# Mixing matrices between x's two halves, the loop's branch hint only in turns that go back, and the last stores on three queues

## The diff under test

Three edits. In the prologue SyncE issues x's first half, then its three mixing matrices, then x's second half and wq. In TensorE's loop the mark of the branch hint stands under a condition that holds in the turns that go back. In the last block the 64 stores are divided anew: SyncE has 36 of them, ScalarE 20 and GpSimd 8, by eighth of the output as `STORED_BY` lists them; GpSimd counts its own on a semaphore of its own.

```diff
-HELPED = range(4, 8)
+STORED_BY = {"sp": [range(BB)] * 2 + [range(0, 3)] * 4 + [range(0, 4)] * 2,
+             "act": [range(0)] * 2 + [range(3, 6)] * 4 + [range(4, 8)] * 2,
+             "pool": [range(0)] * 2 + [range(6, 8)] * 4 + [range(0)] * 2}
+BY_POOL = [16 * sum(len(bs) for bs in STORED_BY["pool"][h * 4:h * 4 + 4]) for h in range(2)]
@@ SyncE, prologue
-            def load_tokens(blk):
-
-                for h in range(2):
+            def load_tokens(blk, hs=range(2)):
+
+                for h in hs:
...
             sp.dma_start(idm[:, :], ids_mix).then_inc(ids_landed, 16)
-            load_tokens(0)
-            land(0, (0,))
+            load_tokens(0, (0,))
             sp.wait_ge(ids_landed, 16)
             load_mix(0, 1, MIX_BY["sp"])
+            load_tokens(0, (1,))
+            land(0, (0,))
             sp.dma_start(ida[:, :], ids_adapter).then_inc(const_landed, 16)
@@ SyncE, last block
-                        store(m, 1, m // HC, range(0, BB, 2 if m in HELPED else 1))
+                        store(m, 1, m // HC, STORED_BY["sp"][m])
@@ GpSimd, after the last block
+            k = Counts(pool, NBLK - 1, True)
+            pool.wait_ge(spans_ready, NBLK)
+            slot = {b: pool.value_load(slots[0:1, b:b + 1], min_val=0, max_val=BB - 1) for b in range(6, BB)}
+            for m in range(2, 6):
+                pool.wait_ge(drained[m % 2], k.use[m % 2] + (k.fuse[m % 2] + (5 * NC + m) // 2 + 2))
+                for b in STORED_BY["pool"][m]:
+                    pool.dma_start(out[NBLK - 1, :, m:m + 1, b * T:b * T + T],
+                                   xT[:, m:m + 1, bass.ds(slot[b] * T, T)]).then_inc(stored_by_pool, 16)
             for h in range(2):
-                pool.wait_ge(out_stored[h], 16 * BB * (NBLK - 1) + 16 * BB * HC)
+                pool.wait_ge(out_stored[h], 16 * BB * (NBLK - 1) + 16 * BB * HC - BY_POOL[h])
+            pool.wait_ge(stored_by_pool, sum(BY_POOL))
@@ TensorE, loop
                 experts(k)
-                again = pe.mark_branch_hint_location()
+                with pe.If(i < NBLK - 2):
+                    again = pe.mark_branch_hint_location()
@@ ScalarE, last block
-                                for b in range(1, BB, 2)}
+                                for b in range(3, BB)}
...
-                        for m in HELPED:
+                        for m in range(2, NC):
...
-                            for b in slot:
+                            for b in STORED_BY["act"][m]:
```

More of the change, by code:

```diff
@@ L275, in build @@
         const_landed = sem("const_landed")
-        ids_landed, mix_by_pool = sem("ids_landed"), sem("mix_by_pool")
+        ids_landed, mix_by_pool, stored_by_pool = sem("ids_landed"), sem("mix_by_pool"), sem("stored_by_pool")
         mix_zeroed = sem("mix_zeroed")
```

## The program it belongs to

```python
# x: (32, 64, 1024); ids_mix, ids_adapter: (32,)
W = cond_weights[ids_mix]                       
h = einsum('bct,bcd->bdt', x, W)                 # mixing
q, k, v = h @ Wq, h @ Wk, h @ Wv                 # 16 heads of 64, rotary on q and k
x = x + softmax(causal(q @ k.T) / 8) @ v @ Wo
y = einsum('bij,bkj->bik', x, adapter[ids_adapter])
g = softmax([y, ratio] @ gate_w + gate_b)        # ratio: mean |y| of late over early tokens
f = [tanh, gelu, silu]; e_n = f[n](y @ w1[n] + b1[n]) @ w2[n] + b2[n]
x = x + sum of the row's two best e_n, weighted  # the choice is that of the row's first token
```

## Where the time went without the edit

| what | before |
|---|---|
| time, median of 3 runs | 2148.29 us (2145.66 to 2150.85) |
| profiled execution: its own time | 2146.39 us |
| profiled execution: its span | 2144.3 us |
| mean granted TensorE clock | 0.985 |
| TensorE busy | 2068.7 us, 96% |
| VectorE busy | 1442.4 us, 67% |
| ScalarE busy | 1023.0 us, 48% |
| GpSimd busy | 386.1 us, 18% |
| HBM read and written over the span | 176 GB/s |

### One profiled run, no edit

The page is one execution under the profiler, slowest core; times in us unless marked ns, Lnnn a source line. Parts: engine busy times, 40 slices in busy tenths (PEclk is TensorE's granted clock), DMA queues, the critical chain, the costliest instruction groups (busy, mean ns, idle before and its releaser), DMA issues.

```text
span 2144.3 us, 36250 instructions
## 1 busy us (share of the span) xinstructions
PE 2068.7 (96%) x11448; PEld 1775.7 (83%) x11448; DVE 1442.4 (67%) x1738; ACT 1023.0 (48%) x1366; POOL 386.1 (18%) x214
## 2 busy tenths in 40 slices
PE   8999899999999999999999999999999999889998
PEld 7887787788889888878889988877878997668898
DVE  3666777886556676877656767787664575765466
ACT  3343555554324455655434435565442453773234
POOL 2453024343000002344100001433400000000000
PEclk8999999999999999999999999999999999999999
DMA  4222655562274775564338485655326548775654
GB/s 155 79 69 78 210 188 203 187 208 79 82 239 150 229 256 186 189 210 161 99 117 251 156 276 199 214 187 203 112 89 216 167 163 280 269 272 148 222 171 128
DMA packets 227713, 380.54 MB, mean 177 GB/s; under 512 B 81956, under 2 KB 147540, under 8 KB 225492
## 3 DMA queue, kind: packets, MB, share of 16 engines
q1 hardware_dynamic: 223828, 369.38, 52.4%
q0 software_dynamic: 1248, 8.44, 1.0%
q10 hardware_dynamic: 2464, 0.56, 0.1%
HBM read 344.77 MB, written 33.55 MB: 176 GB/s over the span
## 4 chain that ended last, share of the span: by engine, by line
PE 65%; DVE 12%; issue 7%; ACT 6%; POOL 5%; DMA 3%; SPq 2%; DVEq 0%; ACTq 0%; POOLq 0%
PE banks L708 19%; PE banks L710 18%; PE banks L709 18%; DVE w_lo_t L1442 5%; POOL scratch L660 3%; PE banks L816 3%; PE banks L817 2%; ACT w_hi_t L1144 2%; PE banks L834 1%; DVE row_max L1494 1%; DVE scratch L1490 1%; POOL raw L650 1%; SPq L580 1%; DVE row_sum L1498 1%; POOL raw L649 1%
## 5 line engine op out<-in xcount | busy, mean ns | idle before, releaser
L1442 DVE TENSOR_TENSOR w_lo_t<-raw,w_hi_t 128x1024 fp32r<-128x1024 f32 x552 | 714.5, 1316 | 73.3 <-ACT w_hi_t L1144 70.0
L1144 ACT ACTIVATE w_hi_t<-raw 128x1024 fp32r<-128x1024 f32 x552 | 565.8, 1054 | 242.0 <-PE banks L710 214.9
L708 PE MATMUL banks<-ha_hi,w_hi_t 128*128 128x512 f32 (+1 forms) x1536 | 564.0, 367 | 5.7 <-DVE scratch L1475 2.4
L710 PE MATMUL banks<-ha_hi,w_lo_t 128*128 128x512 f32 (+1 forms) x1536 | 555.9, 362 | 0.0
L709 PE MATMUL banks<-ha_lo,w_hi_t 128*128 128x512 f32 (+1 forms) x1536 | 555.9, 362 | 0.0
L708 PEld LDWEIGHTS banks<-ha_hi,w_hi_t 128*128 128x128 f32 x1536 | 289.8, 189 | 57.4 <-issue 9.0
L710 PEld LDWEIGHTS banks<-ha_hi,w_lo_t 128*128 128x128 f32 x1536 | 289.8, 189 | 40.8
L709 PEld LDWEIGHTS banks<-ha_lo,w_hi_t 128*128 128x128 f32 x1536 | 290.0, 189 | 37.8
L708 PE MATMUL banks<-yy,w_hi_t 128*128 (+1 forms) x768 | 259.1, 337 | 2.1 <-ACT scratch L1287 1.5
L709 PE MATMUL banks<-yy,w_hi_t 128*128 (+1 forms) x768 | 257.0, 335 | 0.9 <-issue 0.9
L710 PE MATMUL banks<-yy,w_lo_t 128*128 (+1 forms) x768 | 256.9, 334 | 0.0
(11 more groups left out here) (148 smaller groups left out, 2790.1 us busy)
## 6 DMA issues: line engine op xcount, KB each, us to landing
raw<-in_adapter_w SPq DMA_DIRECT2D x232, 512.0 KB, 4.3
raw<-in_w SPq DMA_DIRECT2D x192, 512.0 KB, 3.4
qk_land<-in_wq SPq DMA_DIRECT2D x32, 512.0 KB, 5.0
qk_land<-in_wk SPq DMA_DIRECT2D x32, 512.0 KB, 5.8
raw<-in_wv SPq DMA_DIRECT2D x32, 512.0 KB, 4.2
raw<-in_wo SPq DMA_DIRECT2D x32, 512.0 KB, 4.9
y_dram<-yy SPq DMA_DIRECT2D x32, 512.0 KB, 6.2
yy<-y_dram SPq DMA_DIRECT2D x32, 512.0 KB, 6.9
```

The costliest lines, as they stand in the source:

```text
L708: pe.matmul(dst, l_hi, r_hi, start=start, stop=False)
L710: return pe.matmul(dst, l_lo, r_hi, start=False, stop=stop)
L1144: return act.activation(dst, src, ACT.Copy)
L1442: return dve.tensor_tensor(dst, src, hi.bitcast(F32), ALU.subtract)
```

## Timing with the edit

New time over old: 0.9955, so close to no change.

| what | before | after |
|---|---|---|
| time, median of 10 runs each, same chip | 2145.48 us (2139.19 to 2151.60) | 2138.06 us (2133.25 to 2140.96) |
| ratio after / before | | 0.9955, 95% interval 0.9943 to 0.9967 |
| profiled execution: its own time, its span | 2146.39 us, 2144.3 us | 2138.62 us, 2136.9 us |
| mean granted TensorE clock | 0.985 | 0.985 |
| start of the first mixing matmul | 14.03 us | 10.62 us |

The change is 7.4 us faster by the medians, about 0.45% by the ratio.

A forecast was written before the change was run, and what follows sets the result against it. TensorE, busy 96% of the span, was taken to bound the kernel. Gains of 3 (start), 8 (clock), 2.5 (loop exit) and 4 (stores) were summed as 17 us, giving 2131; predicted 2132 us, 2125 to 2142 in 8 of 10.

The forecast's parts named there:

- the earlier start: Start: mixing matrices queue behind less data, TensorE begins mixing from about 11 instead of 14.03 us; 2.5 to 3 us.
- a clock that stays up: After the start: with TensorE's idle gap closed the clock mostly stays up; up to 10 us, counted as 8.
- the stop behind the loop: Way out of the loop: TensorE's 3.31 us stop, taken as instructions fetched for the branch not taken; 2.5 us.
- the stores: Last block: SyncE's 48 back-to-back stores divided 36, 20 and 8, last four out by about 2136.8; 4 us.
- 2.5 us behind the last issue: End of kernel: the tail of 2.5 us after the last store's issue stays as it was.
- GpSimd's slower issue: Last stores: GpSimd issues at 0.5 to 0.66 us each, so the 5 us gain is counted as 4.
- a small wait for them: Start: x's second half and wq are issued 5 us later, so TensorE may wait; clock gain counted as 8.
- near 2139: Whole kernel: the time in us if the clock falls all the same.

## Afterwards

### Why the prediction was right in two terms and wrong in two

The forecast was 2132 us, in a range of 2125 to 2142, as a sum of four gains: 3 us from the earlier start, 8 from a clock that stays up, 2.5 from the stop behind the loop, 4 from the stores (17.5 together, taken as 17). The measured 2138.06 us lies in the range; a gain of 7.4 us is less than half of the sum.

**The main cause of the measured gain is the two ends.** The mixing matrices no longer queue behind the second half of x and wq, so TensorE's first mixing matmul starts at 10.62 instead of 14.03 us: 3.4 us, where 3 were forecast. And the last stores no longer wait for SyncE, which issued 48 of them back to back: the stretch from the last addition to the end is 6.20 instead of 9.84 us, 3.6 where 4 were forecast. Together that is 7.0 us by the traces; the kernel with these two edits and without the third measured a ratio of 0.9975 (0.9963 to 0.9986), 3.0 to 7.9 us. The rest of the kernel changed little in sum: matched one by one, the last matmul starts at 2130.25 instead of 2134.02 us, 3.8 us sooner. The forecast of the stores came out in part by luck. It kept 2.5 us behind the last issue; the last issue did come 4.9 us closer to the last addition, but the stretch behind it grew to 3.8 us, and the forecast had taken off 1 us for something else, GpSimd's slower issue.

**The step that failed: "since the gap closes I think the clock mostly stays up".** The idle time of 2.90 us ahead of the mixing did close, and the clock fell all the same, at about 16.5 us, and was low (1.2 instead of 2.4 GHz) for 17 us. In place of the gap stood a new wait that the change itself made. With x's second half and wq issued after the mixing matrices, VectorE splits x's last pieces while GpSimd works on wq; the two pieces take 3.45 us instead of 2.36, and TensorE waits 0.70 us in the middle of the mixing, until 16.16. With that overlap alone taken away (GpSimd made to wait until x is split) the clock stayed at 1.00 and the kernel took 2128.72 us, 10.2 less than the changed kernel beside it. So the overlap at this place costs the clock. It is not the two engines' work as such: with 12 warming matmuls instead of 8 they overlap in the same way, between 15 and 16 us TensorE runs mixing matmuls beside both without a pause, and the clock is 1.00. What is left is that TensorE has to wait inside the mixing; that this wait is the link is argued, not shown, as its length does not decide (see the open points). The forecast had named "a small wait for them" as its doubt and took 2 us off for it, and had even named the outcome "near 2139" if the clock fell; it did not see that the term could be lost whole with the gap closed.

That the time came out so near to 2139 is luck: that figure counted 2.5 us for the stop behind the loop, which did not come, and it started from 2148.29 us, the median of three runs, where the ten runs beside the changed kernel gave 2145.48. The two errors cancel.

That VectorE and GpSimd slow each other here agrees with the Trainium skill, page "SBUF — State Buffer", section "Who interferes with whom": a VectorE instruction with two inputs in SBUF contends with a GpSimd instruction that reads SBUF, as its second input comes through the shared read interface. Both had that form, and the trace agrees from either side: GpSimd's first two instructions on wq took 2.13 and 2.25 us where they met VectorE's, and 1.28 us with VectorE at rest.

The size of the clock's term was about right: 8 us were forecast. With the clock held, TensorE reached the first transposes of attention at 40.72 us, against 48.22 and 47.42 in two traces of the changed kernel, 6.7 to 7.5 us sooner; the medians differ by 10.2, with four runs from 2126.29 to 2134.00. The form of the mixing's matmuls was no obstacle: with 16 warming matmuls instead of 8 the mixing began at 18.27 us and ran at the full clock to its end.

**The second step that failed: the 2.5 us for the stop behind the loop.** The stop was read rightly: the 3.31 us are gone where the hint is given only in turns that go back, and four kernels that give it in every turn have a stop of 2.92 to 3.31 us. So it does come from the hint in the turn that leaves the loop. But the runs show no gain that is left of it. The condition around the hint alone measured a ratio of 1.0003 (0.9989 to 1.0016), and putting the hint back into the changed kernel made 0.7 us of difference by the medians. From the same wait of 0.54 us ahead of the stop to the last matmul TensorE takes 298.8, 299.0, 302.5 and 302.7 us in four kernels with the stop, and 299.0, 299.5, 301.1 and 301.3 in four without. In the changed kernel most of the time is given back within some 10 us: TensorE reaches the adapter's weights sooner than they are split and waits 1.81 us instead of 0.78, and the lower clock that follows covers more work there, with sixteen transposes at 3.51 instead of 1.89 us. With the condition alone the wait is 1.81 us too, but the clock stayed up there and the time was lost only after 1877 us, with a lower mean clock between 1905 and 1935 us (0.77 against 0.89). The forecast took an idle stretch for a loss of its length, without asking what the next wait hangs on.

**Open:** what decides that a wait lets the clock fall. In the first trace of the changed kernel TensorE waited once, 0.70 us, and the clock fell some 0.3 us after; in a second trace it waited 0.43 us until 16.39 and 0.51 us until 18.42, and the clock fell inside the second wait. With the overlap taken away it waited 0.41 us until 14.28 and 0.50 us until 17.65, and nothing fell, nor did it with one wait of 0.50 us in the mixing behind 12 or 16 warming matmuls. So it is not length alone, and whether place or chance decides was not tried; each of these is a single traced execution. Why the stop's gain is lost so late where the condition stands alone is not shown. That the stop is a fetch of instructions was the forecast's reading; the runs show only that it goes with the hint.

### What to carry to other kernels

When a change closes TensorE's idle time, look for the next wait that takes its place, however short: here waits of 0.43 to 0.70 us went with 14 to 17 us at the lower clock, some 7 us of time. Before moving a load, ask which two engines will now work at once on data that arrives together, and whether one of them is what TensorE waits for. And a stop that ends ahead of weights that are still on their way is worth at most what is left after the wait for those weights: measure its gain at the last matmul, not at the stop.
